# A rewritten attention stage: eight heads per item instead of two heads of four items, packed queries and keys

## The diff under test

Each step now does all eight heads of one item. Query and key columns are packed without padding: columns 0 to 31 of every head fill two chunks (four heads in the four row quarters of each), columns 32 to 47 of all heads fill a third, with 16 rows per head. A group of four items thus needs three query and three key products. A score is the sum of two float32 matmuls with 32 rows each; for the second, the keys' third chunk is stored twice, masked to one head of each pair. The values carry a 49th column of ones per head, so the sums of the exponentials come out of the product with the values; ScalarE no longer sums them. Scores and transposed probabilities share four banks, one per row quarter; the queries' and keys' products share one bank, and the transposed input and values another; context transposes and output products have their own. The pipeline starts 8 steps ahead (before 5) and ends in 3 plain steps behind (before: one step and a special end for the last four items). Biases come in 24 small loads instead of 4. The weights' packing in the graph convolution takes three operations per piece, and four memsets there are dropped.

```diff
-            raw = w_raw[m % 3][:, k * D:(k + 1) * D]
-            if m < 2:
-                hi, lo = (part.rearrange("p (h d) -> p h d", h=H)[:, :, 0:DH] for part in (hi, lo))
-                raw = raw.rearrange("p (h d) -> p h d", h=H)
-            return raw, hi, lo
+            return [(raw, hi, lo)] if m >= 2 else list(zip(head_parts(raw, H), packed_parts(hi, H), packed_parts(lo, H)))
...
-        v_sb = [sb(f"b_v{p}", [128, GB, D]) for p in range(2)]
-        prob = [sb(f"b_prob{p}", [128, 2, GB, S]) for p in range(2)]
+    T = 4
+    W = H // T
+    VC = DH + 1
+    N_PROD = 2 * KC
+    FIRST_PROD = (0, 2, 3, 5)
+    SECOND_PROD = {0: 1, 2: 4}
+        q_sb = [sb(f"b_q{p}", [128, KC, NT]) for p in range(2)]
+        k_sb = [sb(f"b_k{p}", [128, KC + 1, NT]) for p in range(2)]
+        v_sb = [sb(f"b_v{s}", [128, H, VC]) for s in range(PERIOD)]
+        prob = [sb(f"b_prob{p}", [128, W, T, S]) for p in range(2)]
-        p_q = ctx.enter_context(nc.psum_tensor("b_p_q", [128, NT], F32))
-        p_k = ctx.enter_context(nc.psum_tensor("b_p_k", [128, NT], F32))
-        p_s = ctx.enter_context(nc.psum_tensor("b_p_s", [128, 2, GB, S], F32))
-        p_pT = ctx.enter_context(nc.psum_tensor("b_p_pT", [128, 2 * GB, S], F32))
-        p_m = ctx.enter_context(nc.psum_tensor("b_p_m", [128, 512], F32))
+        p_sp = ctx.enter_context(nc.psum_tensor("b_p_sp", [128, T, 2, W, S], F32))
+        p_qk = ctx.enter_context(nc.psum_tensor("b_p_qk", [128, NT], F32))
+        p_x = ctx.enter_context(nc.psum_tensor("b_p_x", [128, 512], F32))
+        p_o = ctx.enter_context(nc.psum_tensor("b_p_o", [128, 512], F32))
-        LEAD, TAIL = 5, 7
+        LEAD, TAIL = 8, 3
...
             # ScalarE
+                def exps(n, w):
+                    act.wait_ge(s_max, n.no * W + (w + 1))
+                    for t in range(T):
+                        e = act.activation(prob[n.odd][:, w, t, :], prob[n.odd][:, w, t, :], ACT.Exp,
+                                           bias=neg_max[n.odd][:, w * T + t:w * T + t + 1])
+                    e.then_inc(s_exp, 1)
...
             # TensorE
+                def scores(n):
+                    pe.wait_ge(s_qk_sb, (n.over(GB) + 1) * N_PROD)
+                    wait(pe, s_pT_sb, n.no - 1)
+                    wait(pe, s_logit, n.no * W)
+                    c = slice(n.sub * S, (n.sub + 1) * S)
+                    q, k = q_sb[n.par], k_sb[n.par]
+                    for w in range(W):
+                        for t in range(T):
+                            r = slice(32 * t, 32 * t + 32)
+                            pe.matmul(p_sp[:, t, 0, w, :], q[r, w, c], k[r, w, c], start=True, stop=False)
+                        for t in range(T):
+                            r = slice(32 * t, 32 * t + 32)
+                            mm = pe.matmul(p_sp[:, t, 0, w, :], q[r, W, c], k[r, W + w, c], start=False, stop=True)
+                    mm.then_inc(s_sc, 1)
...
                 # order of TensorE's step n after: scores(n); transposes of input n+8; product(n, FIRST_PROD[n.sub]);
                 # transposes of probabilities n-1 and context n-2; values n+4; probabilities times values n-1;
                 # output product n-2; and where n.sub is 0 or 2:
+                    if group_exists(n) and n.sub in SECOND_PROD:
+                        product(n, SECOND_PROD[n.sub])
```

More of the change, by code:

```diff
@@ L10, with head_parts, packed_parts @@
 F32R = mybir.dt.float32r
+def head_parts(ap, n_heads):
+    by_head = ap.rearrange("p (h d) -> p h d", h=n_heads)
+    halves = by_head[:, :, 32:].rearrange("p (w t) d -> p w t d", w=2)
+    return by_head[:, :, 0:32], halves[:, 0], halves[:, 1]
+def packed_parts(ap, n_heads):
+    rest = ap[:, n_heads * 32:].rearrange("p (t w d) -> p w t d", w=2, d=16)
+    return ap[:, 0:n_heads * 32].rearrange("p (h d) -> p h d", h=n_heads), rest[:, 0], rest[:, 1]
 def phase_graph_conv(nc, ident, exponent, x_ring, x1_out, s_free, s_x1_in, x, x_T, adj, w_gcn, rows_gcn, x1,
@@ L332, in low_piece @@
                     pool.wait_ge(s_ahi, j + 1)
-                    raw, hi, lo = piece(j)
-                    pool.tensor_tensor(lo, raw, hi.bitcast(F32), ALU.subtract).then_inc(s_alo, 1)
+                    for raw, hi, lo in piece(j):
+                        last = pool.tensor_tensor(lo, raw, hi.bitcast(F32), ALU.subtract)
+                    last.then_inc(s_alo, 1)
                 def half(i, off, layer):
@@ L453, in half @@
                         act.wait_ge(s_wload[j // KC % 3], 16 * (N_LAYER + 1 + j // (3 * KC)))
-                        act.wait_ge(s_const, 7)
-                        raw, hi, _ = piece(j)
-                        act.activation(hi, raw, ACT.Copy).then_inc(s_ahi, 1)
+                        for raw, hi, _ in piece(j):
+                            last = act.activation(hi, raw, ACT.Copy)
+                        last.then_inc(s_ahi, 1)
                 def norm_apply(q):
@@ L777, in phase_attention @@
     DH = D // H
-    HP = 64
-    NCH = H * HP // 128
     GB = 4
@@ L795, in phase_attention @@
         w1_hi, w1_lo = w1_split
-        b_qk = sb("b_b_qk", [128, 2, NCH])
+        b_qk = sb("b_b_qk", [128, 2, KC])
+        half_mask = sb("b_half_mask", [128, W])
+        half_bias = sb("b_half_bias", [128, W])
         rows = sb("b_rows", [128, 4, D])
@@ L804, in phase_attention @@
         xT_lo = [sb(f"b_xT_lo{p}", [128, KC, NT], F32R) for p in range(2)]
-        q_sb, k_sb = ([sb(f"b_{a}{p}", [128, NT]) for p in range(2)] for a in "qk")
-        v_sb = [sb(f"b_v{p}", [128, GB, D]) for p in range(2)]
-        prob = [sb(f"b_prob{p}", [128, 2, GB, S]) for p in range(2)]
[L808 to L812, removed]
+        q_sb = [sb(f"b_q{p}", [128, KC, NT]) for p in range(2)]
+        k_sb = [sb(f"b_k{p}", [128, KC + 1, NT]) for p in range(2)]
+        v_sb = [sb(f"b_v{s}", [128, H, VC]) for s in range(PERIOD)]
+        prob = [sb(f"b_prob{p}", [128, W, T, S]) for p in range(2)]
+        neg_max = [sb(f"b_neg_max{p}", [128, W * T]) for p in range(2)]
+        r_sum = sb("b_r_sum", [128, H])
+        pT_sb = sb("b_pT_sb", [128, T, W, S])
+        context = [sb(f"b_context{p}", [128, D]) for p in range(2)]
         cT_hi = sb("b_cT_hi", [128, KC * 128], F32R)
@@ L877, in wait, with score_bank, steps, next_group @@
                 eng.wait_ge(s, value)
-        def flat(ap):
-            return ap.rearrange("p a b -> p (a b)")
+        def score_bank(t):
+            return p_sp[:, t, :, :, :].rearrange("p a w s -> p (a w s)")
         def t_bank(j):
-            if j.static and j.no < 5:
-                return (p_c, flat(p_pT[:, 0:GB, :]), flat(p_pT[:, GB:2 * GB, :]), flat(p_s[:, 0, :, :]), p_c)[j.no]
-            return p_m
-        LEAD, TAIL = 5, 7
[L892 to L898, removed]
+            if j.static and 0 <= j.no < GB:
+                return (p_o, p_c, score_bank(0), score_bank(1))[j.no][:, 0:D]
+            return p_x[:, 0:D]
+        LEAD, TAIL = 8, 3
+        def steps(eng, step):
             for n in range(-LEAD, PERIOD):
                 step(Item(0, n))
-            with eng.Fori(1, n_batch // PERIOD - 1) as i:
+            with eng.Fori(1, n_batch // PERIOD - 2) as i:
                 for off in range(PERIOD):
                     step(Item(i, off))
-            for n in range(n_batch - PERIOD, n_batch + tail):
+            for n in range(n_batch - 2 * PERIOD, n_batch + TAIL):
                 step(Item(0, n))
+        def next_group(n):
+            return n.over(GB) + 1
+        def group_exists(n):
+            return not n.static or 0 <= next_group(n) < n_batch // GB
+        def prods_before(n, p):
+            return next_group(n) * N_PROD + p
         def three_passes(eng, out, a, b, start, stop):
@@ L932, in _ @@
                 sp.dma_start(rows[:, :, :], rows_at).then_inc(s_small, 16)
-                sp.wait_ge(s_const, 1)
                 for a in range(2):
-                    for h in range(2):
-                        sp.dma_start(b_qk[h * HP:h * HP + DH, a, :], bqk[a, h]).then_inc(s_small, 16)
+                    for t in range(T):
+                        of = bqk[a, t % 2]
+                        sp.dma_start(b_qk[32 * t:32 * t + 32, a, 0:W], of[0:32, t // 2::2],
+                                     allow_slow_non_contiguous=True).then_inc(s_small, 16)
+                        for w in range(W):
+                            r = 32 * t + 16 * w
+                            pair = 2 * w + t // 2
+                            sp.dma_start(b_qk[r:r + 16, a, W:W + 1], of[32:DH, pair:pair + 1],
+                                         allow_slow_non_contiguous=True).then_inc(s_small, 16)
                 for b in range(GB):
@@ L962, in step @@
                         sp.dma_start(x2[j.no], x2_out[j.odd][:, :]).then_inc(s_store[j.odd], 16)
-                    if n.static and 0 <= n.no - n_batch < XR:
-                        sp.wait_ge(s_store[n.odd], 16)
+                    k = n.no - (n_batch - XR) if n.static else -1
```

(240 more changed lines are left out.)

160 lines of the change are left out of this document (38 added, 122 removed).

## The computation

```python
q = split_heads(x @ wq + bq); k = split_heads(x @ wk + bk); v = split_heads(x @ wv + bv)
scores = einsum('bhqd,bhkd->bhqk', q, k) * 48 ** -0.5 + adj[:, None]
ctx = einsum('bhij,bhjd->bhid', softmax(scores), v)        # back to 128 x 384 per item
x = _rmsnorm(x + ctx @ wo + bo, alpha1, gamma1)
```

## The kernel as it stood

| | before |
|---|---|
| time, median of 3 runs | 2595.95 us |
| profiled execution: time / span | 2593.76 / 2592.0 us |
| TensorE busy (PE) / weight loads (PEld) | 97% / 87% of the span |
| VectorE / ScalarE / GpSimd busy | 67% / 45% / 42% of the span |
| granted TensorE clock, mean | 0.985 |
| PE busy, 20 to 820 us (graph convolution) | 789.69 of 800 us |
| PE / DVE / ACT busy, 1300 to 1400 us (attention) | 96.36 / 49.38 / 54.70 of 100 us, clock 0.97 |
| PE busy, 1600 to 2550 us (attention's end, feed-forward) | 929.41 of 950 us |

### One profiled run, no edit

The page is one execution under the profiler, slowest core; times in us unless marked ns, Lnnn a source line. Parts: engine busy times, 40 slices in busy tenths (PEclk is TensorE's granted clock), DMA queues, the critical chain, the costliest instruction groups (busy, mean ns, idle before and its releaser), DMA issues. The chain is left out here.

```text
span 2592.0 us, 50079 instructions
## 1 busy us (share of the span) xinstructions
PE 2502.6 (97%) x15936; PEld 2261.4 (87%) x15936; DVE 1725.9 (67%) x4630; ACT 1174.5 (45%) x3104; POOL 1084.1 (42%) x1180
## 2 busy tenths in 40 slices
PE   7999999999999979999999999979999999999997
PEld 7999999999999978878888888868999999999997
DVE  7999999999999964545445445564555555555555
ACT  4555555555555545556555555652222222222222
POOL 5666666666666650212221122232344333423344
PEclk9999999999999989999999999999999999999999
DMA  3111111111111121211111121122111111111110
GB/s 149 45 48 44 48 44 48 44 48 44 48 44 48 44 79 34 62 56 49 56 53 58 43 65 58 55 92 94 49 37 56 43 47 49 46 52 36 52 46 25
DMA packets 104678, 138.09 MB, mean 53 GB/s; under 512 B 10608, under 2 KB 101232, under 8 KB 104560
## 3 DMA queue, kind: packets, MB, share of 16 engines
q1 hardware_dynamic: 104560, 136.43, 16.6%
HBM read 98.64 MB, written 37.75 MB: 53 GB/s over the span
## 5 line engine op out<-in xcount | busy, mean ns | idle before, releaser
L1555 ACT ACTIVATE c_hid<-c_p_f,c_b_col 128x512 f32<-128x512 f32 x192 | 132.4, 690 | 510.6 <-PE c_p_f L1694 504.7
L1601 DVE CAST c_hid_hi<-c_hid 128x512 fp32r<-128x512 f32 x192 | 103.3, 538 | 316.6 <-ACT c_hid L1555 316.6
L1711 PE MATMUL c_p_f<-c_w_hi,c_hid_hi 128*128 128x384 f32 x768 | 258.9, 337 | 4.8 <-DVE c_hid_lo L1603 4.8
L1712 PE MATMUL c_p_f<-c_w_lo,c_hid_hi 128*128 128x384 f32 x768 | 258.5, 337 | 0.0
L1713 PE MATMUL c_p_f<-c_w_hi,c_hid_lo 128*128 128x384 f32 x768 | 258.2, 336 | 0.0
L997 POOL TENSOR_TENSOR b_r_rms<-b_mean_sq,k_exponent 128x1 f32<-128x1 f32 x64 | 36.0, 563 | 530.3 <-DVE b_mean_sq L1094 530.3
L1692 PE MATMUL c_p_f<-c_xT_hi,k_w_hi 128*128 128x512 f32 x576 | 231.1, 401 | 1.2 <-DVE c_xT_lo L1587 1.2
L1694 PE MATMUL c_p_f<-c_xT_hi,k_w_lo 128*128 128x512 f32 x576 | 227.1, 394 | 0.0
L1693 PE MATMUL c_p_f<-c_xT_lo,k_w_hi 128*128 128x512 f32 x576 | 226.0, 392 | 0.0
L1503 POOL TENSOR_TENSOR c_r_rms<-c_mean_sq,k_exponent 128x1 f32<-128x1 f32 x64 | 49.2, 769 | 407.0 <-DVE c_mean_sq L1620 407.0
L1016 ACT ACTIVATE b_prob<-b_prob,b_neg_max 128x128 f32<-128x128 f32 x512 | 198.1, 393 | 0.5 <-DVE b_neg_max L1142 0.5
(11 more groups left out here) (243 smaller groups left out, 7859.8 us busy)
## 6 DMA issues: line engine op xcount, KB each, us to landing
x_scratch<-k_x_out SPq DMA_DIRECT2D x128, 192.0 KB, 1.9
c_x_in<-x_scratch SPq DMA_DIRECT2D x32, 768.0 KB, 4.5
k_x_ring<-x_scratch SPq DMA_DIRECT2D x68, 192.0 KB, 2.4
a_xT_in<-in_x_T_dram SPq DMA_DIRECT2D x64, 192.0 KB, 2.6
k_x_ring<-in_x_dram SPq DMA_DIRECT2D x64, 192.0 KB, 2.3
b_x_res<-x_scratch SPq DMA_DIRECT2D x64, 192.0 KB, 2.7
out_dram<-c_o_out SPq DMA_DIRECT2D x64, 192.0 KB, 1.9
a_adj_in<-in_adj_dram SPq DMA_DIRECT2D x64, 64.0 KB, 2.0
```

Source lines behind the costliest of these rows:

```text
L1555: act.activation(hid[:, :], p_f1[par][:, :], ACT.Silu, bias=b1_col[:, f:f + 1]).then_inc(s_silu, 1)
L1601: dve.tensor_copy(hid_hi[par][:, :], hid[:, :]).then_inc(s_hid_hi, 1)
L1711: pe.matmul(p_f2[b][:, 0:D], hid_hi[par][:, c], w2_hi[:, f, :], start=(f == 0), stop=False)
L1712: pe.matmul(p_f2[b][:, 0:D], hid_hi[par][:, c], w2_lo[:, f, :], start=False, stop=False)
```

## Measured

The kernel now needs 2.7% less time.

The changed kernel takes 2525.9 us (median of 4 runs, 2523.98 to 2526.92) against 2596.39 us before, measured beside it: ratio 0.9728, 95% interval 0.9711 to 0.9745, so 70.5 us less. The profiled execution took 2523.98 us, its span is 2522.3 us. The page of the kernel after: the span and busy times, and the granted clock in tenths over 40 slices.

A forecast was written before the change was run, and what follows sets the result against it. The prediction took TensorE's issue to bound the attention stage and summed products, context waits, score work, and start and end as -70 - 9 + 51 + 6 = -22 us, about 2574 us, range 2522 to 2600 us.

The forecast's parts named there:

- Products, 70 us less: Attention stage: dropping half a query or key product of 2.19 us per item, 64 times, saves 70 us on TensorE.
- Score work, 51 us more: Attention steps: sixteen more score instructions, their weight loads one behind the other, cost 0.8 us a step, 51 us in all.
- the other reading, quarters side by side: Attention scores: the four row quarters work at once, span stays near 1.10 us a step; about 2523 us, chance 0.3.
- Waits for the context, 9 us less: Attention stage: TensorE's waits for the divided context, 9 us in all, should go, using the context of two steps ago.
- Start and end, 6 us more: Attention stage's ends: the plain end and 24 small loads ahead of the first low parts may cost some 6 us.
- The way to end slower: Attention steps: scores cost the full 0.97 us, shared banks expose half a microsecond of waits each; about 2611 us, slower 0.11.

## Afterwards

### Why the prediction was wrong

The forecast was 2574 us, 22 us faster; measured were 2525.9 us, 70.5 us faster. The direction and the main mechanism were right, one cost was not.

**The main cause.** The time fell because TensorE bounds the attention stage and a group of four items now needs six query and key products instead of eight, while the finer scores cost nothing in return. Both halves are shown: with the two missing products computed again the kernel took 2600.96 us (75 us more), and with the scores in two row quarters instead of four it took 2596.85 us (71 us more). Either alone gives back the whole gain, with the two quarters 57 of the 71 us in the scores themselves.

**Products, 70 us less.** Right: half a product of 2.19 us in each of 64 steps was foreseen, 75 us came back when they were added again. The average step fell from 11.44 to 10.34 us.

**Score work, 51 us more.** This step failed. The forecast read from the weight loads (0.061 us for 128 columns, 0.032 us for 64) that loads go one behind the other whatever rows they fill, and so charged 0.8 us a step for sixteen more instructions. Measured: 32 instructions take 1.10 us, the same as 16 before, so the step costs nothing. The rate of before was that of two row groups already working side by side: in the runs that moved all scores to one or two quarters, and in the changed kernel with four, an instruction came every 0.111, 0.056 and 0.028 us. Going from two to four halves the price, and half the price times twice the instructions is no change.

The trace of before held the sign. Its loads of 128 columns that fill all 128 rows came every 0.109 us, which is about the rate of a single quarter and not the scores' 0.061 us. That 64 columns came at half of 0.061 us, on which the forecast leaned, does not show serial loads either: those matmuls go in turn to two halves of the output's rows and may have run side by side themselves, which no run tested.

The forecast named the other reading, quarters side by side, with 2523 us, and gave it 0.3. That this lies 3 us from the measured time is in part luck. Beside the scores it had TensorE's waits, start and end come out 3 us shorter in sum and its matmuls 70 us; in the trace of the stage TensorE idles 8.6 us more and is busy 74.4 us less.

On this the Trainium skill (TensorE: Matmul & The Clock Gate, "The mechanism") says that a weight load overlaps running matmuls only when it goes to another row group. The scores agree: with four groups instead of one the time from one instruction to the next falls by 0.111/0.028 = 4.0, and that of a step's scores, with their start and end, from 3.77 to 1.10 us, by 3.4. The products do not: in the kernel after, those of 512 columns fill all four groups and start every 0.23 us, and the load of 0.19 us for the next one starts with the matmul ahead of it and runs beside it (the product of this load starts at 1303.25 us):

```profile
1303.01 0.40 PE L922 MATMUL b_p_qk<-b_xT_lo,k_wq_hi 128*128 128x512 f32 x1
1303.02 0.19 PEld L923 LDWEIGHTS b_p_qk<-b_xT_hi,k_wq_lo 128*128 128x128 f32 x1
```

So the rule taken by itself does not hold for the products; what the runs show is that scores in different row groups go side by side.

**Waits for the context, 9 us less.** Right as far as the trace shows: that wait is gone from PE's list. It was not timed alone.

**Start and end, 6 us more.** Too small. The 24 small bias loads alone cost 8.6 us: with 4 loads in their place the kernel took 2517.27 us. TensorE waited 15.6 us for its fifth input, most of it because the queue issued the small loads for 13.7 us ahead of the inputs; with 4 loads it still waited 4.9 us. The last steps, which have no products, show 6.5, 6.0 and 2.4 us of waits for the probabilities' copy, the logits and the context's low part; what of them the special end of before would have saved was not tried. In all, TensorE is idle 8.6 us more in the stage.

**The way to end slower** (scores at their full price and half a microsecond of bank waits a step) did not come: the shared score banks and the single product bank show no waits inside the loop. Its 2611 us also left out the 6 us for start and end; with them the terms give 2617 us.

### What to carry to other kernels

The price of a small matmul depends on how many row groups of the array its neighbours use, not on their number alone: here a contraction cut into 32-row pieces and spread over four quarters made 32 instructions as cheap as 16 in two groups, and that is what made unpadded packing pay. A rate read from a trace belongs to the packing it was measured in; before carrying it over, look in the same trace for a row of the same size in another packing, such as the 0.109 us of the full-height loads here. When a stage begins, issue the loads that its first work needs ahead of the small ones: each of the 24 held the queue for 0.57 us.

### What the runs showed of the hardware

- Scores in one row quarter did not always hold the clock, though TensorE was busy without a gap: behind one step's 3.93 us of them the granted clock was 0.59 for 3.6 us, and the 512-column matmuls took 0.63 instead of 0.40 us, while behind the next step's it stayed at 1.00. From 1100 to 1600 us, inside the loop, it was 0.89, against 0.98 with two quarters and 0.99 with four. The run with one quarter lost 250 us where the scores' own time accounts for 171. Why the clock fell behind some steps only was not tested.
- A load of a few hundred bytes holds the issuing queue as long as one of many kilobytes: 24 loads of 0.1 to 0.2 KB took 972.08 - 958.36 = 13.7 us, 0.57 us each, while four loads of 64 KB took 1.85 us, 0.46 us each.
